# The last group of a graph network: relation layers with PSUM places of their own, signals by bank and graph, and the last scaling on VectorE

## What was changed

In the last group xW and PV are put into other PSUM banks (4 and 5 in layer 0, 2 and 3 in layer 1) than q, k and the scores. The exponentials signal for every graph and PV for every bank (two graphs), where each gave one signal for the group. The bias row that GpSimd added to xW of layer 1 in every group is added once, at the start, to the bias row of layer 0's norm, which reaches the residual of layer 1 instead: the rows of the attention sum to one. In the last group the final gain and bias are applied by VectorE, two operations for every graph, the first of them ahead of the reciprocal deviation, and every graph is stored by itself. At the start the loads of the layers' weights, on SyncE, and the small loads of GpSimd wait until the first transposes have landed. The end lists are ordered anew, which changes the waits that TensorE takes ahead of its steps with them.

```diff
-GPSIMD = ["C1.cWb-4", "N.rs+1", "C0.rs-3", "M.lo1-1", "C1.rs-4", "M.lo3-1", "C1.af-4", "A.x1b-1",
-          "M.lo5-1", "C0.af-3", "M.lo7-1", "N.xb+0", "A.rs+0"]
+GPSIMD = ["N.rs+1", "C0.rs-3", "M.lo1-1", "C1.rs-4", "M.lo3-1", "C1.af-4", "A.x1b-1", "M.lo5-1",
+          "C0.af-3", "M.lo7-1", "N.xb+0", "A.rs+0"]
...
-              "C1.xW-3", "M.up7-1", "C0.PT-2", "M.down3-1", "C0.PV-2", "M.down4-1", "M.down5-1",
-              "M.down6-1", "M.down7-1", "C1.PT-3", "C1.PV-3", "C0.q-1", "C0.k-1", "C0.S-1",
-              "C0.xW-1", "C1.k-2", "C0.PT-1", "C0.PV-1", "C1.q-2", "C1.S-2", "C1.xW-2", "C1.PT-2",
-              "C1.PV-2", "C1.k-1", "C1.q-1", "C1.xW-1", "C1.S-1", "C1.PT-1", "C1.PV-1"]
...
+              "C1.PT-3", "M.down7-1", "C1.xW-3", "C1.PV-3", "C0.q-1", "C0.k-1", "C0.S-1", "C0.xW-1",
+              "C0.PT-1", "C1.k-2", "C0.PV-1", "C1.q-2", "C1.S-2", "C1.xW-2", "C1.PT-2", "C1.PV-2",
+              "C1.k-1", "C1.q-1", "C1.S-1", "C1.xW-1", "C1.PT-1", "C1.PV-1"]
+SCALAR_END = ["M.up2-2", "A.PT0-1", "M.up3-2", "A.exp1-1", "M.up4-2", "C0.q-3", "C0.k-3", "A.PT1-1",
...
+GPSIMD_END = ["C0.rs-3", "C1.rs-4", "M.lo1-1", "M.lo3-1", "C1.af-4", "M.lo5-1", "A.x1b-1",
+              "C0.af-3", "M.lo7-1", "C0.rs-2", "C1.rs-3", "C0.af-2", "C0.rs-1", "C0.af-1",
+              "C1.af-3", "C1.rs-2", "C1.af-2", "C1.af-1", "C1.rs-1"]
...
         LATE = NG - 3
+        ROWS_LAST = (4, 2)
         x3_late = (xhatN, xhat)
...
         def rows_of(l, g):
-            first = places(l, g)["bank"]
+            first = ROWS_LAST[l] if number(g) == NG - 1 else places(l, g)["bank"]
             return ps[:, first:first + 2, :].rearrange("p c (b d) -> p (c b) d", d=D)
...
                         if g == (0, 0):
+
+                            sp.wait_ge(m_xT, TURN)
                             weights_of_layers()
...
                     elif what == "sto":
 
-                        need_apart(sp, p_c[1], g, 1, 1)
-                        sp.dma_start(rows(out_dram, g), x3_of(g)).then_inc(st_out, 16)
+                        if number(g) < NG - 1:
+                            need_apart(sp, p_c[1], g, 1, 1)
+                            sp.dma_start(rows(out_dram, g), x3_of(g)).then_inc(st_out, 16)
+                        else:
+                            for b in range(B):
+                                sp.wait_ge(d_out, b + 1)
+                                apart(sp)
+                                sp.dma_start(rows(out_dram, g)[:, b], x3_of(g)[:, b]).then_inc(st_out, 16)
...
                         if stage == "N" and g == (0, 0):
+
+                            pool.wait_ge(m_xT, TURN)
                             more_columns()
-                    elif what == "cWb":
-
-                        need(pool, a_cW[1], g, 1, 1)
-                        p = places(1, g)
-                        by_graph(p["cW"], p["cW"], cwb_row[:, :], ALU.add, p_cW)
                     elif stage == "C0" and what == "af":
...
-                    elif stage == "C1" and what == "af":
+                    elif stage == "C1" and what == "af" and number(g) < NG - 1:
                         affine(g, 1, x3_of(g), x3_of(g))
...
                             need(act, d_cmax[l], g, 1, 1)
                             for b in range(B):
-                                last = act.activation(cs[:, l, b], cs[:, l, b], ACT.Exp,
-                                                      bias=cmax[:, l, b:b + 1],
-                                                      accum_out=csum[:, l, b:b + 1])
-                            last.then_inc(a_cexp[l], 1)
+                                act.activation(cs[:, l, b], cs[:, l, b], ACT.Exp, bias=cmax[:, l, b:b + 1],
+                                               accum_out=csum[:, l, b:b + 1]).then_inc(a_cexp[l], 1)
                         elif what == "xW":
                             need(act, t_cW[l], g, 1, 1)
 
-                            need_used(act, t_cPV, g, l, first=[(t_PT, NG * B)])
+                            need_used(act, t_cPV, g, l, 2, first=[(t_PT, NG * B)])
...
                     prep(dve.tensor_tensor(cb_col[:, :, 1], cb_col[:, :, 1], ps[:, 7, 0:2], ALU.add))
-                    prep(dve.tensor_copy(cwb_row[:, :], ps[:, 7, D:2 * D]))
+                    prep(dve.tensor_tensor(cb_row[:, 0, :], cb_row[:, 0, :], ps[:, 7, D:2 * D], ALU.add))
...
 
-                            need(dve, a_cexp[l], g, 1, 1)
+                            need(dve, a_cexp[l], g, B, B)
...
                             need(dve, d_csc[l], g, 1, 1)
-                            need(dve, t_cPV[l], g, 1, 1)
-
-
                             need(dve, p_c[0], g, 1, l)
                             if l == 0:
                                 need(dve, a_cT[1], g, 1, 0)
                                 need(dve, d_cT[1], g, 1, 0)
                             residual = (x2, x3_of(g))[l]
                             for b in range(B):
+                                need(dve, t_cPV[l], g, 2, b // 2 + 1)
                                 last = dve.scalar_tensor_tensor(rows3[:, b], rows_of(l, g)[:, b],
                                                                 cscale[:, l, b:b + 1], residual[:, b],
                                                                 ALU.mult, ALU.add)
...
+                        elif what == "xh" and l == 1 and number(g) == NG - 1:
+
+                            need(dve, d_mv[3], g, 1, 1)
+                            for b in range(B):
+                                dve.scalar_tensor_tensor(rows3[:, b], rows3[:, b], mv[:, 3, b, 0:1], cg_row[:, 1, :],
+                                                         ALU.subtract, ALU.mult).then_inc(d_gain, 1)
+                            need(dve, p_rs[3], g, 1, 1)
+                            for b in range(B):
+                                dve.wait_ge(d_gain, b + 1)
+                                dve.scalar_tensor_tensor(rows3[:, b], rows3[:, b], rs[:, 3, b:b + 1], cb_row[:, 1, :],
+                                                         ALU.mult, ALU.add).then_inc(d_out, 1)
                         elif what == "xh":
                             norm(g, 2 + l, rows3, rows3)
...
                     elif at == ("C1.q", -1):
                         pe.wait_ge(d_cy[1], NG - 1)
+                    elif at == ("C1.S", -1):
+                        pe.wait_ge(a_cq[1], NG)
                     elif at == ("C1.xW", -1):
-                        pe.wait_ge(a_cq[1], NG)
+                        pe.wait_ge(d_o, 4 * NG)
+                        pe.wait_ge(a_gelu, 8 * NG)
+                    elif at == ("C1.PT", -1):
                         pe.wait_ge(a_ck[1], NG)
-                    elif at == ("C1.S", -1):
+                    elif at == ("C1.PV", -1):
                         pe.wait_ge(a_cW[1], NG)
-                    elif at == ("C1.PT", -1):
-                        pe.wait_ge(a_cW[1], NG)
-                    elif at == ("C1.PV", -1):
-                        pe.wait_ge(d_cS[1], NG)
-                        pe.wait_ge(a_cPT[1], NG)
 
                     if what in QK:
                         i = QK.index(what)
...
                         elif what == "PT":
-                            need(pe, a_cexp[l], g, 1, 1)
                             for b in range(B):
+                                need(pe, a_cexp[l], g, B, b + 1)
                                 last = pe.transpose(keys_of(l, g, l)[:, b], cs[:, l, b], ident[:, :])
                             last.then_inc(t_cPT[l], 1)
                         elif what == "PV":
                             need(pe, a_cPT[l], g, 1, 1)
-                            if l == 0:
-                                need(pe, a_cW[0], g, 1, 1)
-                            else:
-                                need(pe, p_cW, g, 1, 1)
+                            need(pe, a_cW[l], g, 1, 1)
                             for b in range(B):
-                                last = pe.matmul(rows_of(l, g)[:, b], cs[:, l, b], places(l, g)["cW"][:, b], start=True, stop=True)
-                            last.then_inc(t_cPV[l], 1)
+                                last = pe.matmul(rows_of(l, g)[:, b], cs[:, l, b], places(l, g)["cW"][:, b],
+                                                 start=True, stop=True)
+                                if b % 2:
+                                    last.then_inc(t_cPV[l], 1)
 
             run(TENSOR, TENSOR_END, iteration)
 
 
```

More of the change, by code:

```diff
@@ L87 @@
-SCALAR_END = ["A.PT0-1", "M.up2-2", "A.exp1-1", "M.up3-2", "C1.xT-4", "M.up4-2", "C0.k-3", "C0.q-3",
[8 rows of a table removed]
-VECTOR_END = ["C1.max-5", "M.mT-2", "A.S0-1", "A.max0-1", "Q.v1-1", "A.S1-1", "C0.st-4", "C1.PV-5",
[10 rows of a table removed]
[L107 to L110, removed]
@@ L111 @@
-SYNC_END = ["M.ldC-2", "A.oT-1", "C1.xT-4", "M.mT-1", "C1.xT-3", "C0.xT-2", "M.ldC-1", "C1.sto-4",
-            "C0.xT-1", "C1.xT-2", "C1.sto-3", "C1.xT-1", "C1.sto-2", "C1.sto-1"]
```

(88 more changed lines are left out.)

## The computation

```python
x = _L0_gnn_ref(x, adj, adj, ...)      # attention, MLP, residuals
mask = adj == 0
for k in range(2):
    q = x @ Wq[k].T + bq[k]            # [b, 128, 128]
    kk = x @ Wk[k].T + bk[k]
    scores = where(mask, -1e10, q @ kk.T / sqrt(128))
    attn = where(mask, 0.0, softmax(scores, axis=2))
    ctx = (attn @ x) @ Wc[k].T
    x = layer_norm(x + ctx, ln_g[k], ln_b[k])
```

## Where the time went without the edit

| | before |
|---|---|
| median of 3 runs | 2104.08 us (2099.52 to 2104.42) |
| the profiled execution's own time | 2106.19 us |
| its span in the profile | 2103.9 us |
| TensorE matmul busy | 1877.8 us (89%) |
| VectorE busy | 1699.8 us (81%) |
| ScalarE busy | 1563.6 us (74%) |
| GpSimd busy | 1019.8 us (48%) |
| TensorE busy, 190 to 1850 us | 1554.98 of 1660 us, granted clock 1.00 |
| TensorE busy, 1970 to 2040 us | 59.69 of 70 us, granted clock 0.90 |
| TensorE busy, 2040 to 2104 us | 31.98 of 64 us, granted clock 0.77 |

### One profiled run, no edit

One profiled execution on the slowest core, in us unless ns is written; L12 is line 12 of the kernel. 1 busy time (PEld: TensorE's weight loads), 2 busy tenths in 40 slices (PEclk: granted clock), 3 DMA queues, 4 the chain that ended last, 5 costly groups with the idle time before them and its releaser, 6 DMA issues.

```text
span 2103.9 us, 44316 instructions
## 1 busy us (share of the span) xinstructions
PE 1877.8 (89%) x15704; PEld 1351.8 (64%) x15704; DVE 1699.8 (81%) x3398; ACT 1563.6 (74%) x2996; POOL 1019.8 (48%) x1304
## 2 busy tenths in 40 slices
PE   4778899999999999999999999999999999999884
PEld 2545567666666666666666676666666666666662
DVE  3766788888888888888888888888888888888653
ACT  1466677778877777888777778877777788777651
POOL 2012335555544555555445555554555555445575
PEclk9698899999999999999999999999999999999997
DMA  6223344433344443333444443344444334444211
GB/s 151 66 46 81 91 101 101 103 85 82 86 110 101 111 101 95 84 84 91 101 111 111 101 86 82 85 101 101 111 103 104 82 82 87 108 101 86 66 36 41
DMA packets 441610, 192.46 MB, mean 91 GB/s; under 512 B 347760, under 2 KB 416368, under 8 KB 441392
## 3 DMA queue, kind: packets, MB, share of 16 engines
q1 hardware_dynamic: 440368, 188.04, 38.1%
q0 software_dynamic: 544, 0.80, 0.3%
q10 hardware_dynamic: 480, 0.79, 0.2%
HBM read 38.55 MB, written 16.78 MB: 26 GB/s over the span
## 4 chain that ended last, share of the span: by engine, by line
PE 61%; ACT 14%; DVE 10%; POOL 9%; issue 4%; DMA 1%; SPq 1%; DVEq 0%; POOLq 0%; ACTq 0%
PE ps L327 17%; PE ps L329 16%; PE ps L328 16%; PE ps L1296 6%; POOL area L543 4%; PE ps L1361 3%; DVE st L746 2%; DVE area L759 2%; ACT L683 2%; ACT cs L704 2%; POOL hid_l L334 2%; DVE area L899 2%; ACT L704 2%; POOL rs L538 2%; POOL ve L536 2%
## 5 line engine op out<-in xcount | busy, mean ns | idle before, releaser
L662 ACT ACTIVATE area<-area,nmax 128x128 f32<-128x128 f32 x1024 | 312.6, 390 | 17.0 <-DVE nmax L874 16.3
L536 POOL TENSOR_TENSOR ve<-mv,eps_cols 128x4 f32<-128x4 f32 x128 | 62.4, 487 | 479.2 <-DVE mv L751 479.0
L334 POOL TENSOR_TENSOR hid_l<-area,hid_h 128x512 f16<-128x512 f32 x128 | 156.5, 1223 | 284.7 <-ACT hid_h L686 284.7
L327 PE MATMUL ps<-w_h,hid_h 128*128 128x256 f16 x1024 | 279.2, 273 | 13.6 <-POOL hid_l L334 12.5
L329 PE MATMUL ps<-w_h,hid_l 128*128 128x256 f16 x1024 | 279.0, 272 | 0.0
L328 PE MATMUL ps<-w_l,hid_h 128*128 128x256 f16 x1024 | 279.0, 272 | 0.0
L683 ACT ACTIVATE area<-ps,b_col 128x512 f32<-128x512 f32 x256 | 176.1, 688 | 44.7 <-PE ps L329 38.0
L327 PE MATMUL ps<-rot_h,w_h 128*128 128x512 f16 x512 | 198.7, 388 | 8.6 <-ACT area L683 5.4
L328 PE MATMUL ps<-rot_l,w_h 128*128 128x512 f16 x512 | 197.5, 386 | 0.0
L329 PE MATMUL ps<-rot_h,w_l 128*128 128x512 f16 x512 | 197.5, 386 | 0.0
L543 POOL TENSOR_TENSOR area<-area,cwb_row 128x256 f32<-128x256 f32 x128 | 89.9, 732 | 198.5 <-ACT area L712 198.5
(11 more groups left out here) (200 smaller groups left out, 5911.3 us busy)
## 6 DMA issues: line engine op xcount, KB each, us to landing
qkS<-qk SPq DMA_DIRECT2D x378, 128.0 KB, 2.3
xin<-in_x SPq DMA_DIRECT2D x32, 512.0 KB, 4.6
adj_in<-in_adj SPq DMA_DIRECT2D x64, 256.0 KB, 2.8
out<-x SPq DMA_DIRECT2D x30, 512.0 KB, 2.8
area<-in_L_gnn_w SPq DMA_DIRECT2D x1, 1024.0 KB, 7.2
area<-in_L_gnn_w SPq DMA_DIRECT2D x2, 512.0 KB, 10.3
rot_h<-sA_h SPq DMA_TRANSPOSE x64, 2.8
rot_l<-sA_l SPq DMA_TRANSPOSE x64, 2.7
```

The lines of the kernel that those rows point to most:

```text
L327: pe.matmul(dst, lh, rh, start=start, stop=False, **kw)
L334: eng.tensor_tensor(hid_l[:, c % RING, :], hidden[:, c % 2, :], hid_h[:, c % RING, :], ALU.subtract).then_inc(done, 1)
L662: last = act.activation(sc[:, b % 2, h], sc[:, b % 2, h], ACT.Exp, bias=nmax[:, b, h:h + 1])
```

## Expected

The prediction took TensorE as full but for its waits in the middle, and the chain of waits through all engines as the end's limit. Middle 12, end 15 and start 4 us sum to 31 us: 2073 us, range 2061 to 2088 us.

## On the chip

The kernel now needs 1.3% less time.

The changed kernel takes 2075.15 us (median of 4 runs, 2074.79 to 2076.64) beside 2103.32 us of the kernel before in the same comparison: ratio 0.9868, 95% interval 0.9853 to 0.9882, or 28.2 us less. The profiled executions have spans of 2073.3 and 2103.9 us, 30.6 us apart.

What follows compares the result with a forecast made beforehand.

Steps and rivals of the forecast that it cites:

- The middle: TensorE's wait for GpSimd's bias pass, 0.6 us a group, would shrink by about 0.4 us: 12 us in 32 groups.
- The end, bias pass: At the end the 2.88 us bias pass lies on the chain of waits; about 2.5 us of it goes.
- The end, last scaling: After the last statistics, one VectorE pass of some 1.7 us replaces three passes, 5 us less; smaller stores give 0.5 us.
- The end, scores ahead of xW: Last group: scores follow q's eviction, nearly 4 us earlier; xW takes part back, signals by graph return it: 4 us.
- The end, lists and signals: Last group: earlier scores with signals by graph 4 us, scaling half hidden behind PV 0.8 us, layer 0 and lists 2 us.
- The start: First transpose, 9.24 us beside other loads, should be several us shorter issued alone; weights land later: 4 us counted.
- The way to the slower side: Starts 8 us later, no gain at the end, lists costing 5 us, middle's wait reappearing: 2117 us; chance of slower 0.02.

## Afterwards

### Why the prediction held in total, and where its steps missed

The main cause of the measured 28.2 us (0.9868 of the time, interval 0.9853 to 0.9882) is the last stretch of the kernel, behind the last group's attention: 127.3 us in the trace before, 104.5 us after. Most of that comes from the new order of steps there and the finer signals, which alone made the kernel 15.7 us faster. The start gives the rest, 7.5 us in the traces. The steady turns, nine tenths of the span, give nothing: 1875.9 and 1875.6 us. 2073 us was predicted, with 12 us from the middle, 15 us from the end and 4 us from the start. That the total was close is luck: the 12 us that the middle did not give were filled by an end and a start that gave more than they were counted with.

**The middle, 12 us predicted, nothing measured.** This step was wrong. The prediction took GpSimd's pass that added a bias row to xW as what PV waits for, since TensorE's wait of 15.7 us stood under it, and left 0.2 us a turn for the releaser behind it. But PV waits for two things, and in the turn that was read they ended at 905.35 us (the pass) and 905.30 us (ScalarE's copy of the transposed scores). A kernel that only lost the pass took 2104.41 us beside 2104.54 us (ratio 1.0003, interval 0.9993 to 1.0012), and its wait ahead of PV was 15.9 us, now under ScalarE. In the changed kernel GpSimd has 94.4 us less to do (925.4 us busy instead of 1019.8 us), and the middle, where nearly all of that lies, gains nothing from it. The name in a row of waits is that of the last releaser by the profile; how far ahead of the second it is has to be read from one turn's timeline, and here it was 0.05 us.

**The end, bias pass, 2.5 us predicted, nothing measured.** The same kernel shows it: the pass was on the chain of waits, 2.88 us long, and taking it away changed the time by nothing that can be measured. Its place on the chain was again a tie: it ended at 2063.20 us, and ScalarE's copy at 2063.17 us.

**The end, last scaling, 5.5 us predicted with the smaller stores, 6 us measured.** With gain and bias put back on GpSimd and the group stored whole, the kernel took 2081.63 us, 6.5 us more, and the stretch from the last sum (VectorE's scaling of what PV made, with the residual added) to the end went from 9.4 back to 15.5 us. The mechanism and size were right: one pass of 1.66 us lies behind the reciprocal deviation instead of 1.38 + 2.77 + 2.76 us. Per graph that is 0.42 us on VectorE for two operations at once and 0.69 us on GpSimd for one. The Trainium skill, page "GPSIMD Engine Reference", section 3.1 on elementwise work, gives 4497 ns on GpSimd against 2293 ns on VectorE for an addition of 2048 elements a partition and advises VectorE for such work; at 256 elements the trace agrees in direction, with a ratio of 1.7 although VectorE's instruction does two operations.

**The end, scores ahead of xW, the largest part of a term of 4 us.** This step held, but it is the order of steps that does it and not the new PSUM banks. A kernel with the new end lists and the shared banks, old signals and old scaling took 8.4 us from the second last group's last sum to the last mask (VectorE's adding of the mask to the scores), where the kernel before took 12.9 us. TensorE's q and k in this stretch were busy for 4.64 and 5.30 us, at granted clocks of 0.59 and 0.50, so 0.7 us of the difference is the clock's and 3.9 us the order's.

**The end, own PSUM banks, no term of their own; about 2 us measured.** What they give is behind the scores, where the transposes no longer wait for xW's eviction: with the last group put back into the shared banks the time from mask to sum was 7.6 us in layer 0 and 7.3 us in layer 1, and 5.8 to 5.9 us in both with own banks. In time they are worth 2.2 us by medians (1.5 us by ratios, intervals overlapping), so this part is shown by the marks and not by the time alone.

**The end, lists and signals, 6.8 us predicted in three terms (4 us for earlier scores and signals by graph, 0.8 us for the scaling by bank, 2 us for layer 0 and the lists), 15.7 us measured.** This is the term that was most under-sized. With the waits at the start, the own banks and the last scaling on VectorE undone, what was left took 2089.94 us beside 2105.68 us (0.9925, interval 0.9908 to 0.9942). With one signal for each group's exponentials and PV as before it took 2097.11 us (0.9963, interval 0.9950 to 0.9976). So the new end lists are worth 8.6 us and the finer signals 7.2 us on top of them. The prediction priced both mainly by the last group. Of the 8.0 us that the lists take off the last stretch in the traces, 2.8 us are there by the second last group's sum, ahead of the earlier scores. Of the 8.0 us that the signals take off on top, 6.1 us are there by that sum, while from mask to sum in the last group they give 0.8 us in each layer. In the first 20 us of the stretch the wait of the transposes for the exponentials fell from 4.2 to 3.0 us with the signals, and TensorE did 61 matrix products before, 68 with the lists and 78 with the signals as well, at granted clocks of 0.74, 0.83 and 0.91. So part of both gains is clock that came back with a busier TensorE; how much of it was not separated. In the middle the same signals gained nothing; that other work fills such waits there is likely but not shown. How the lists' gain divides among their moved steps was not tried.

**The start, 4 us predicted, 7 us measured.** Without the two waits for the first transposes the kernel took 2082.44 us, 7.3 us more (6.7 us by ratios). The direction and the mechanism were right: the second half of the first transpose takes 9.5 us from issue to landing beside the weights' and GpSimd's loads, and 2.72 us with both held back. Which of the two kinds of load costs more was not tried. The Trainium skill, page "DMA: Bandwidth & Descriptors", section "Issuing engines are not separate DMA queues", says that transfers started by SyncE, ScalarE and GpSimd interleave on the same 16 DMA engines; the trace agrees, as in the kernel before the transpose was issued at 15.22 us, ahead of the loads of the layers' weights, whose first went out at 16.51 us, and still landed only at 24.46 us. The prediction kept some us back for weights that land late. No such cost shows: the transpose landed 6.5 us sooner, the first addition of the attention's output started 7.5 us sooner, and all of it reached the end.

**The way to the slower side**, forecast at 2117 us, had one part that came true: the middle's saved wait stood again at the next eviction, the copy of the scores. Its other parts, late weights that make TensorE wait and end lists that cost time, did not come about.

### What to carry to other kernels

A row that names one releaser says nothing of how close the second one is; before a wait is booked as a gain, the end of every operand it needs is read from one turn's timeline. When all turns overlap and one engine is full, look for time at the two ends of the kernel: here 30.3 of the 30.6 us between the two traces came from a tenth of the span. There the order of steps, and signals that release work a part at a time, were worth more (15.7 us) than new places in PSUM (about 2 us) or a faster engine for the last pass (6 us).

### What the runs showed of the hardware

TensorE's clock moves marks of the last stretch by one to two us between executions with the same code ahead of them. The last q and k, 12 products, ran at a granted clock of 0.50, its lower level of 1.2 GHz, in the kernel before (2068.40 to 2074.00 us). In the changed kernel's profiled execution the mean was 0.57: nine products at the lower level and the last three at the full one. In the kernel with the last scaling put back on GpSimd, where the code up to there is the same, it was 1.00, which is 2.4 GHz. The windows of the latter two (start:end length; busy us and count of PE, PEld, DVE, ACT, POOL; granted clock; DMA share; GB/s):

```profile
2050.40:2056.20 5.80, 4.74 (x12) 1.60 (x12) 2.64 (x10) 0.79 (x2) 4.28 (x7) 0.57 0.26 90
```

```profile
2051.30:2055.10 3.80, 2.76 (x12) 1.09 (x12) 2.66 (x10) 0.73 (x2) 3.66 (x7) 1.00 0.00 0
```

The same 12 products cost 4.74 us or 2.76 us. The idle time of TensorE ahead of them is one thing that differs between kernels. These are the first of the 12 products in the kernel before and in the one with the last scaling put back:

```profile
2068.40 0.61 PE L327 MATMUL ps<-xT_h,cqk_h 128*128 128x512 f16 x1 [1.81 <-DVE area L954]
```

```profile
2052.26 0.39 PE L326 MATMUL ps<-xT_h,cqk_h 128*128 128x512 f16 x1 [0.97 <-DVE area L948]
```

In the three kernels whose PV gives one signal for the group TensorE sat idle for 1.81 to 1.85 us ahead of these products, and in all three they began at the lower level. In the five with a signal for each bank it sat idle for 0.97 us; four ran the products at the full clock and one, the changed kernel itself, did not. So the signals by bank may have saved clock here too, but the one exception stays open.

The lower clock is why the changed kernel's profiled execution needs 9.3 us from the second last group's sum to the last mask where the four other kernels with these signals need 7.2 to 7.3 us, and so why gains of two us at the end are better read from stretches at one clock, or from the medians of several runs, than from one span.
